# Waiting for sums once in four gathers, with VectorE's order and the head steps of a graph kernel moved

## The diff under test

GpSimd waits only before every fourth gather, and then for the sums that free the places of all four. VectorE reads the registers of eight accumulator offsets one item after the first item of the eight has begun and before its other work, for the eight that come next. In the placing of edges VectorE no longer waits for its own step right behind it, but ahead of the next one. The two one-hots of the spreading of edges are made one item apart. In the second graph layer MARGIN is 9 instead of 12, and STEP is 2 instead of 3. VectorE no longer waits for the stores of the normed rows before it sorts the tokens; ScalarE waits for them before the last layer's first item, and GpSimd as before.

```diff
--- before.py
+++ after.py
@@ -59,8 +59,8 @@
 G7 = 7
 G2 = 2
 HALVES = 33
-MARGIN = 12
-STEP = 3
+MARGIN = 9
+STEP = 2
 HEADS = -(-T // G2)
 HIGH, LOW = 7, 8
 DIGITS = 16
@@ -750,14 +750,21 @@
         else:
             one_hots(0)
         regs = {}
+
+
+        def read_offsets(k):
+            i = k * 8
+            regs[k] = reg_values(ENG.DVE, toff[i // P:i // P + 1, i % P:i % P + min(8, ITEMS - i)], (T - 1 + l) * AW)
+
+        read_offsets(0)
         for i in range(ITEMS):
             if l and i + 2 < ITEMS:
                 one_hot(i + 2)
             if not l and i % HOTS == 1 and (i // HOTS + 1) * HOTS < ITEMS:
                 one_hots(i // HOTS + 1)
+            if i % 8 == 1 and (i // 8 + 1) * 8 < ITEMS:
+                read_offsets(i // 8 + 1)
             beside(i)
-            if i % 8 == 0:
-                regs[i // 8] = reg_values(ENG.DVE, toff[i // P:i // P + 1, i % P:i % P + min(8, ITEMS - i)], (T - 1 + l) * AW)
             if i:
                 add_sums(l, i - 1, width, nbank, regs)
         add_sums(l, ITEMS - 1, width, nbank, regs)
@@ -786,8 +793,8 @@
         else:
             g.wait_ge(table_written, 16 * GROUPS)
         for i in range(ITEMS):
-            if i >= RING:
-                g.wait_ge(sum_made, l * ITEMS + i - RING + 1)
+            if i >= RING and i % 4 == 0:
+                g.wait_ge(sum_made, l * ITEMS + min(ITEMS, i + 4) - RING)
             g.indirect_dma_start(ring[:, i % RING, 0:D], None, table,
                                  IndirectOffsetOnAxis(ap=gidx[:, i:i + 1], axis=0)).then_inc(ring_in[i % RING], 16)
             beside(i)
@@ -935,10 +942,11 @@
 
     def place_by_src(r, t):
         g0, ng = ROUNDS[r]
+        if t < T - 1:
+            v.wait_ge(mask_used, r * (T + 1) + T - 1 - t)
         v.wait_ge(mask_made, r * T + T - t)
         v.copy_predicated(by_group(pos_r, ng), by_group(mask_of(ng, t).bitcast(U16), ng),
                           tg(first_at[r], ng)[:, t, :].unsqueeze(2).broadcast_to([P, ng, GW1])).then_inc(mask_used, 1)
-        v.wait_ge(mask_used, r * (T + 1) + T - t)
 
     def rank_in_group(g0, ng, k):
         near = kt1[:, g0 * GW1:(g0 + ng) * GW1].rearrange("p (g e) -> p g e", e=GW1)
@@ -974,13 +982,17 @@
     def group_bank(n):
         return bank[4 + (n % 2 if n * GB >= SLOW else 0)]
 
-    def spread_edges(b):
+    def spread_rows(b):
         cols = batch_columns(b)
         n = cols.stop - cols.start
         if b >= 2:
             v.wait_ge(spread_summed, b - 1)
         v.tensor_tensor(row_hot[:, b % 2, 0:n, :], iota[:, :].unsqueeze(1).broadcast_to([P, n, P]),
                         row_of[:, cols].unsqueeze(2).broadcast_to([P, n, P]), ALU.is_equal)
+
+    def spread_lanes(b):
+        cols = batch_columns(b)
+        n = cols.stop - cols.start
         if b >= 2:
             v.wait_ge(spread_scaled, b - 1)
         lane = lane_hot[b % 2]
@@ -1062,12 +1074,16 @@
                 vs.then(v.memset(pos_r, float(P * LO)))
             if 0 <= k < T:
                 place_by_src(r, T - 1 - k)
+            if k == T:
+                v.wait_ge(mask_used, r * (T + 1) + T)
             if T <= k < T + GW1 - 1:
                 rank_in_group(g0, ng, k - T + 1)
             if k == T + GW1 - 1:
                 places_known(r)
+        for b in batches_due(i - 1):
+            spread_lanes(b)
         for b in batches_due(i):
-            spread_edges(b)
+            spread_rows(b)
 
     def beside_first_scalar(i):
         at = i - SUMS_AT
@@ -2110,10 +2126,9 @@
         v.wait_ge(best_done, 2 * HEADS)
         v.tensor_copy(chosen[:, 0:T], best_at1[:, :, 0])
         vs.then(v.tensor_copy(chosen[:, T:2 * T], best_at1[:, :, 1]))
-        for k in range(3):
-            v.wait_ge(hid_stored[k], 16 * (hid_stores(k) + len(range(k, HEADS, 3))))
         v.wait_ge(g_tr, HEADS)
         route_vector(1, KD * HID1)
+        normed_rows_stored(v)
         v.wait_ge(ew_in, EW)
         regs = {}
         for i in range(SLOTS1 + 1):
@@ -2143,6 +2158,11 @@
                                 ALU.mult).then_inc(f_out, 1)
 
 
+    def normed_rows_stored(q):
+        for k in range(3):
+            q.wait_ge(hid_stored[k], 16 * (hid_stores(k) + len(range(k, HEADS, 3))))
+
+
     def second_choices_vector(i):
         if i == 2:
             route_counts(2)
@@ -2180,6 +2200,7 @@
         regs = {}
         s.wait_ge(ew_in, EW)
         s.wait_ge(routed, 4)
+        normed_rows_stored(s)
         hold_weights(0, regs)
         for i in range(SLOTS1 + 2):
             if i < SLOTS1:
@@ -2248,8 +2269,7 @@
 
     def ffn1_gpsimd():
         g.wait_ge(routed, 4)
-        for k in range(3):
-            g.wait_ge(hid_stored[k], 16 * (hid_stores(k) + len(range(k, HEADS, 3))))
+        normed_rows_stored(g)
         g.wait_ge(x_stored, 16 * (TOKEN_STORES + HEADS))
         for i in range(NX - 1):
             gather_slot(i)
```

## What the kernel has to compute

```python
edge_index = jnp.stack([src, dst])
x = x + gnn0(_layernorm(x), src, dst, W_src, gamma, beta)   # sums of W x[src] by dst, / degree, batch norm, relu
x = x + ffn0(_layernorm(x), ...)                            # gelu(x W1), top 1 of 8 experts
x = x + gnn1(_layernorm(x), edge_index, edge_weight, ...)   # below
x = x + ffn1(_layernorm(x), ...)                            # top 2 of 8 experts of relu(x W1) W2

# gnn0
msgs = (features @ W_src)[src]
sums = segment_sum(msgs, dst); deg = segment_sum(1, dst)
rst = sums / maximum(deg, 1) + features
x = relu((rst - mean) * rsqrt(var + eps) * gamma + beta)

# gnn1
deg = segment_sum(ew_sl, row_sl); dinv = rsqrt(deg)
norm = dinv[row_sl] * ew_sl * dinv[col_sl]
h7 = segment_sum((x @ W)[col_sl] * norm[:, None], row_sl) + b
out = relu(h7 @ W1 + b1) @ W2 + b2
```

## Where the time went without the edit

| | us |
|---|---|
| median of three runs | 3496.45 |
| the profiled execution's own time | 3499.61 |
| its span | 3497.7 |
| busy: PE, DVE, POOL, ACT | 2834.8, 2415.6, 2239.4, 1322.0 |
| L791 gathers of the first graph layer, 830 | 861.6, 1038 ns each |
| L791 gathers of the second graph layer, 830 | 792.4, 955 ns each |
| L744 adds of both, 1660 | 702.4, 423 ns each |

### One profiled run, no edit

How to read it: one execution, slowest core, us unless ns; L and a number is a source line. 1 busy time by engine, 2 the same in 40 slices (tenths; PEclk the granted TensorE clock), 3 DMA queues, 4 the chain that set the end, 5 groups by cost and what they waited for, 6 DMA issues and landing times.

```text
span 3497.7 us, 49634 instructions
## 1 busy us (share of the span) xinstructions
PE 2834.8 (81%) x13479; PEld 2082.7 (60%) x13479; DVE 2415.6 (69%) x6173; ACT 1322.0 (38%) x3306; POOL 2239.4 (64%) x2178
## 2 busy tenths in 40 slices
PE   5777777788888887998899677777777777699999
PEld 4444444566666665665788344445454444489998
DVE  5687788888888887664677566666766766554443
ACT  4444556677777663333111111111111111145554
POOL 1677767777777754400566677777777777256666
PEclk9899878999999999998999778888888888799999
DMA  5333323333333334533566444444444444433443
GB/s 168 101 102 102 92 80 96 101 102 101 103 100 100 102 104 134 156 135 111 156 198 212 118 125 145 135 135 135 138 135 135 134 136 129 69 57 62 68 67 59
DMA packets 209830, 405.70 MB, mean 116 GB/s; under 512 B 48261, under 2 KB 131806, under 8 KB 209296
## 3 DMA queue, kind: packets, MB, share of 16 engines
q0 software_dynamic: 124624, 303.07, 33.5%
q1 hardware_dynamic: 78736, 93.04, 8.0%
q10 hardware_dynamic: 6192, 6.29, 0.6%
HBM read 316.98 MB, written 88.96 MB: 116 GB/s over the span
## 4 chain that ended last, share of the span: by engine, by line
PE 55%; DVE 21%; issue 11%; DMA 5%; ACT 3%; POOL 3%; DVEq 2%; POOLq 0%; ACTq 0%
PE bank L777 15%; DVE acc_or_weights L744 7%; PE bank L2219 6%; PE bank L1813 6%; PE bank L2228 5%; PE bank L1531 5%; DMA ring_or_weights<-scaled_and_whole_rows,item_other_node 4%; PE bank L1302 4%; PE bank L1975 3%; DVE normed L982 2%; POOL ring_or_weights L791 2%; PE bank L1546 2%; PE bank L1101 2%; DVE normed L987 1%; PE bank L1026 1%
## 5 line engine op out<-in xcount | busy, mean ns | idle before, releaser
L791 POOL DMA_INDIRECT ring_or_weights<-gather_table,item_other_node x830 | 861.6, 1038 | 297.2 <-issue 166.9
L744 DVE TENSOR_TENSOR acc_or_weights<-bank,acc_or_weights 128x257 f32 (+1 forms) x1660 | 702.4, 423 | 482.0 <-PE bank L777 392.7
L791 POOL DMA_INDIRECT ring_or_weights<-scaled_and_whole_rows,item_other_node x830 | 792.4, 955 | 255.5 <-issue 176.5
L777 PE MATMUL bank<-ring_or_weights 128*128 128x256 f32 x1660 | 615.8, 484 | 280.2 <-DVE acc_or_weights L744 138.8
L777 PEld LDWEIGHTS bank<-ring_or_weights 128*128 128x128 f32 x1660 | 319.5, 226 | 531.1 <-issue 356.6
L777 PE MATMUL bank<-ring_or_weights,normed 128*128 128x257 f32 x1660 | 517.6, 412 | 113.2 <-DVE acc_or_weights L744 47.5
L777 PEld LDWEIGHTS bank<-ring_or_weights,normed 128*128 128x128 f32 x1660 | 294.8, 200 | 233.7 <-issue 188.5
L1101 PE MATMUL bank<-acc_or_weights,normed 128*98 128x256 f32 x782 | 266.0, 423 | 144.7 <-ACT acc_or_weights L1089 140.5
L736 DVE TENSOR_SCALAR ring_or_weights<-iota_row,item_local_node,item_weight 128x128 f32<-128x128 f32 x830 | 299.7, 361 | 5.4 <-issue 5.4
L1084 ACT ACTIVATE acc_or_weights<-iota_row,ring_or_weights 128x128 f32<-128x128 f32 x782 | 285.8, 391 | 7.0
L1012 ACT ACTIVATE normed<-normed,edge_records_by_src 128x64 f32<-128x64 f32 x784 | 209.4, 341 | 177.8 <-DVE normed L987 173.6
(11 more groups left out here) (357 smaller groups left out, 4555.5 us busy)
## 6 DMA issues: line engine op xcount, KB each, us to landing
hidden_rows<-normed SPq DMA_DIRECT2D x49, 512.0 KB, 2.7
ring_or_weights<-gather_table,item_other_node POOLq DMA_INDIRECT x830, 2.8
ring_or_weights<-scaled_and_whole_rows,item_other_node POOLq DMA_INDIRECT x830, 2.8
acc_or_weights<-in_L_ffn_Wd SPq DMA_DIRECT2D x8, 1024.0 KB, 5.7
acc_or_weights<-in_L_ffn_W SPq DMA_DIRECT2D x16, 512.0 KB, 7.0
gather_table<-normed SPq DMA_DIRECT2D x7, 896.0 KB, 4.1
hidden_rows<-x_rows SPq DMA_DIRECT2D x7, 896.0 KB
gather_table<-normed SPq DMA_DIRECT2D x24, 258.0 KB, 3.5
```

The source lines that it names most:

```text
L744: v.tensor_tensor(into, bank[i % nbank][:, 0:width], into, ALU.add).then_inc(added, 1)
L777: m.matmul(bank[i % nbank][:, 0:width], lhsT=hot, rhs=ring[:, i % RING, 0:width], start=True, stop=True).then_inc(sum_made, 1)
L791: g.indirect_dma_start(ring[:, i % RING, 0:D], None, table, IndirectOffsetOnAxis(ap=gidx[:, i:i + 1], axis=0)).then_inc(ring_in[i % RING], 16)
```

## Timing with the edit

The edit saved 1.2% of the run time.

The changed kernel takes 3453.11 us (median of four runs, 3450.66 to 3461.7) against 3496.51 us before: 43 us less by the medians. The measured ratio is 0.9881, 95% interval 0.9864 to 0.9898, which makes 42 us, with 36 to 48 as its interval. The run whose trace is shown took 3461.7 us and is the longest of the four; the others lie between 3450.66 and 3453.78 us, so the trace holds 38 us of the gain.

What follows compares the result with a forecast made beforehand. Gathers on GpSimd bound both graph layers, except the placing of edges, where VectorE sets the pace. Gains of 18 + 4 + 3 = 25 us, less about 3 us for the ring, make 22 us: 3474 us, between 3460 and 3490.

Steps and rivals of the forecast that it cites:

- 18 us for VectorE's order: First graph layer, mainly the placing of edges: of 21 us and 11 us of VectorE's time hidden, 18 us reach the end.
- the offsets' reading: Placing of edges: every eighth item shows some 0.85 us idle; hiding it saves 18 x 0.6 = 11 us of VectorE's time.
- the cost of one such wait: Placing of edges: VectorE loses 0.14 us to its wait for itself at each of 147 steps, 21 us.
- The share that reaches the end: First graph layer: 18 us of VectorE's hidden 21 us and 11 us reach the end.
- a few us from the last stretch: Last stretch of the first graph layer, gathers 355 of 362 us: gives a few us of VectorE's expected gain.
- GpSimd's grouped wait: Gathers: a wait less gives nothing by itself, since the 0.30 us between two is there even without waits.
- a ring that reaches less far: Gathers under the new wait: the ring acts like one of nine places, costing about 3 us.
- the feared 32 us: Gathers, 700 to 1220 us: if pace needs their lead, some 130 groups lose 0.25 us each, 3506 us; slower: 0.06.
- The tail: After the last items: 4 us from the last pairs' steps moved ahead, 3 us from the stores' wait leaving VectorE's way.
- the head steps: Tail: the last pairs' steps up to the row norm, 6.3 us, move under the last items; counted as 4 us.
- the wait for the stored rows: Tail: the 3.3 us between the last store and the sorting fall out of VectorE's way, 3 us.

## Review

### Why the direction was right and the size half of what came

**The main cause.** 31 of the 43 us come from one moved wait of VectorE in the first graph layer. Behind each of the 147 steps that place edges by their source, VectorE waited for its own step before it went on to the add of the next item. A product of TensorE waits for the add that frees its bank, and a gather waits for the product that frees its place in the ring, so VectorE's lost time came through to GpSimd. With only this wait put ahead of the next placing step, the kernel took 3466.66 us against 3497.45 us, 31 us less; the measured ratio of 0.9900 (0.9884 to 0.9917) makes 35 us, with 29 to 41 as its interval. The 147 steps then ran from 337.8 to 571.6 us instead of from 337.3 to 606.3 us, and the gathers' idle time in that layer fell from 297.2 to 265.0 us.

**The term that was mis-sized: 18 us for VectorE's order.** The prediction priced the wait at 0.14 us a step, had 21 us for the placing and 11 us for the offsets' reading, and let 18 us of these 32 reach the end. The moved wait alone gave 31 us. Two steps of that working failed.

The first is the cost of one such wait. The prediction took the end of the 0.46 us step to the start of the next add, 0.14 us, and had 147 x 0.14 = 21 us. Without a wait the next instruction does not start at the end of the one before but 0.35 us after its start, inside it. With the wait it started 0.60 us after. The price is 0.60 - 0.35 = 0.25 us, and 147 x 0.25 = 37 us of VectorE's time. In the stretch of the placing, with 493 instructions of VectorE before and after, its idle time fell by 22 us, about what the prediction had counted, and its busy time by 13.6 us, which the visible gap does not show. The trace of before had the measure already, in pairs of VectorE's instructions without a wait of the second for the first: the add that starts at 404.66 us is followed 0.34 us later by a placing step.

```profile
405.00 0.45 DVE L939 COPY_PREDICATED acc_or_weights<-acc_or_weights,normed 128x272 f32<-128x272 uint16 x1
```

The Trainium skill, in "VectorE: DVE Perf Modes", section "The DRAIN you can't avoid", reports that for eight copies in a row "the semaphore costs nothing extra here", and says ahead of it that a next instruction that is not held starts earlier. For a placing step and the add behind it the trace agrees with the second and not with the first: 0.60 us from start to start with the wait, 0.35 us without.

**The share that reaches the end.** The second failed step is that 18 of 32 us reach the end, a few us from the last stretch among them, for which the prediction gave no reason. What can be won there is what the gathers wait beyond their 0.30 us each. In the whole first graph layer of before that was 297.2 - 14.0 - 829 x 0.304 = 31 us, 27 of them in the placing, as the prediction had it. With the wait moved it was 265.0 - 12.4 - 829 x 0.304 = 1 us. So all of it went, and the gathers then set the pace: 180.7 us busy and 176 x 0.304 = 53.5 us between them make 234.2 us of the placing's 234. The last gather of the layer started 29.4 us earlier. The 35 us by which the stretch of the 147 steps shrank come near to the 37 us of VectorE's time, but are no proof of that price, since VectorE no longer set the pace at the end.

**The offsets' reading.** The prediction counted 11 us for it. Alone it shortened the stretch of the placing steps by 21 us and gave 5 us (0.9987), as the gathers took 17 us longer in sum while their waits fell by 23 us. On top of the moved wait it added nothing that shows: with both, and with the two one-hots of the spreading made one item apart, the ratio was 0.9908 (0.9892 to 0.9925), with the moved wait alone 0.9900. No wait for sums was left for it to take away.

**GpSimd's grouped wait.** That it gives nothing was right: alone it measured 1.0004 (0.9994 to 1.0015), and the changed kernel with the wait before every gather put back measured 0.9883, where the whole change has 0.9881. The 0.30 us between two gathers stand in the first twelve, which never had a wait; here the fourth gather of the kernel before and its fifteenth, which had one:

```profile
118.87 0.95 POOL L791 DMA_INDIRECT ring_or_weights<-gather_table,item_other_node  x1 [0.30 <-issue]
133.03 1.13 POOL L791 DMA_INDIRECT ring_or_weights<-gather_table,item_other_node  x1 [0.31 <-PE bank L777]
```

The 3 us charged for a ring that reaches less far did not show, and neither did the feared 32 us: with the grouped wait alone the gathers ran 4 to 8 items ahead of the sums instead of 8 to 11, and the pace did not hang on that lead. (The stretch that was feared for, 700 to 1220 us, has 376 gathers and so 94 groups, not 130.)

**The tail.** The prediction had 4 us for the head steps of the last pairs of tiles, which MARGIN and STEP move ahead, and 3 us for the wait for the stored rows. That the last pairs' steps move under the last items, and that the wait for the stored rows leaves VectorE's way, was right. The size was 7 us in the prediction; the head steps and that wait alone gave 12 us (3488.25 against 3500.24 us; ratio 0.9967, 0.9958 to 0.9977). The traced span was 10.3 us shorter, and 7.7 us of it stand between the last gather and the last layer's first product, 55.2 instead of 62.9 us; where the others come from was not found, so the term was short by 1 us there and by 5 us in all. In the trace of the whole change this stretch is 53.1 us. The time from the last add to the last pair's statistics fell from 6.3 to 0.9 us, and the 3.3 us of waiting went whole. The prediction had taken 2.3 of the 6.3 us back for the load on the last items; from the last gather to the last add it was 14.8 us before, 14.5 us after, and 15.9 us with these two edits alone, so some 1 us at most. The head steps and the moved wait were not run apart; what each gave is read from the traces.

**The sum.** The moved wait and the head steps multiply to 0.9900 x 0.9967 = 0.9867, and the whole change measured 0.9881 (0.9864 to 0.9898). Nothing else is needed for it, within that interval.

**What stays open.** Why the gathers took longer in sum with the offsets read early alone, and why the traced run of the changed kernel is 8 to 11 us above its other runs: against the kernel with every gather's wait put back, its first graph layer ended 8.9 us later, with longer gathers (865.4 against 858.9 us). TensorE's granted clock was higher in the placing stretch once VectorE no longer waited, 0.95 from 335 to 615 us with the moved wait alone against 0.84 before. What the clock gave was not separated by a run. The trace bounds its direct part: in the stretch of the placing, VectorE's idle time that ended with a product of TensorE was 13.5 us before and 6.7 us with the moved wait, so some 7 us of VectorE's time at most. With the offsets alone read early, at a granted clock of 0.93 to 0.94, no add had such idle time, so that most of the 13.5 us is likely the reading. How much of the gain came through ScalarE or other work of TensorE is not known.

### What to carry to other kernels

Price an engine's wait for its own instruction by start to start, with and without the wait, from pairs of the same two instructions in the trace, and not by the visible gap: where instructions overlap, the gap hides part of the cost. Put such a wait in front of the instruction that needs the result, with other work between. Before you take out waits, look at the instructions that never had one: the first twelve gathers told that these waits were free. And before you price a gain, count what the engine that sets the pace waits for in all, here 31 us: that is the ceiling, and a saving of VectorE that is larger than it can reach it whole.

### What the runs showed of the hardware

- Two VectorE instructions without a wait between them can overlap: the add (0.42 us) starts 0.35 us after the start of the placing step (0.46 us), and 0.60 us after it when the engine waits for the step by semaphore.
- Gathers on GpSimd run 1.25 us from start to start whether they wait or not, when nothing else holds them: 0.95 us busy and 0.30 us between (the first twelve of the kernel before, without a wait; 830 in 1044 us in its second graph layer, with one each).
- The gather of 128 rows took 951 to 955 ns on average in the second graph layer and 1035 to 1059 ns in the first, where it reads another table and VectorE is busier (287 of 320 us from 900 to 1220 us, against 131 of 200 us from 1960 to 2160 us). In the first layer of the kernel before single ones took 0.94 to 1.96 us, with the median at 0.95. The Trainium skill, "SBUF — State Buffer", section "SBUF: two separate sides", in its warning on the "DVE blocks DMA" trap, says that GpSimd cannot write descriptors while VectorE runs an instruction of the kind that takes the port pair that both share. The direction agrees with this (more of VectorE, longer gathers); no run here shows that VectorE's instructions are the cause, or which of them.
